# Moving the first experts' weight splits, and spreading the second expert's gate weight by two products of a constant

## What was changed

The high copies and low subtractions of the first-layer weights of experts 0 and 1 are issued at other places in their engines' programs. The gate weight of expert 1 is spread by a constant matrix `pick` (ones in rows 1 and 33), built by GpSimd at the start, times the split gate rows `cs`, instead of by products of the broadcast gate weights with the identity; it stands between the second and third tile of expert 0's second products, and in other PSUM banks. Expert 2's first-layer split is put ahead of expert 1's scaling. `low2(0)` and `turn_low(5)` change places. `diag` shares the memory of `hid`.

```diff
-        WEIGHT1 = [bank[5], bank[6]]
+        WEIGHT1 = [bank[6], bank[7]]
...
-        diag = sb("diag", [P, TAPS, P])
+        diag = hid[:, NQ, 0:TAPS * P].rearrange("p (k n) -> p k n", k=TAPS)
...
 # GpSimd, at the start
+            link(g.memset(picked[:, :], 0.0))
+            link(g.affine_select(out=picked[:, :], in_=picked[:, :], compare_op=ALU.not_equal, fill=1.0, base=-1,
+                                 pattern=[[0, P]], channel_multiplier=1))
+            link(g.affine_select(out=picked[:, :], in_=picked[:, :], compare_op=ALU.not_equal, fill=1.0, base=-33,
+                                 pattern=[[0, P]], channel_multiplier=1))
+            g.tensor_scalar(pick[:, :], picked[:, :], 1.0, 0.0, ALU.mult, ALU.add).then_inc(pick_ready, 1)
...
 # ScalarE
-            for n in range(NG - 1):
+            for n in range(4):
                 output_parts(n)
+            high1(0, 16)
+            output_parts(4)
             stream_squares(0)
             stream_squares(1)
             output_parts(NG - 1)
             a.preload_act_table_set("gelu_and_others")
+            high1(1, 16)
             turn_high(2)
...
                 if n == 3:
                     turn_high(3)
-                if n == 5:
-                    high1(0, 16)
-            high1(1, 16)
             high2(0, 16)
...
             a.copy(cs[0:EXPERTS, :], cwT).then_inc(cwT_hi, 1)
+            high1(0, 32)
             expert_high(1, 0, UPS)
-            high1(0, 32)
             expert_high(1, 1, UPS)
...
 # VectorE
             residual(4)
+            low1(0, w1_at(0))
             mlp_rows(1)
...
                 split_hidden(n)
                 if n == 0:
                     turn_low(3)
+                if n == FC + 2:
+                    low1(1, w1_at(1))
...
-            low1(0, w1_at(0))
             second_residual(0)
             second_residual(1)
             second_base(HALF_TILES[0])
-            low1(1, w1_at(1))
             second_residual(2)
...
             expert_rows(1)
+            turn_low(5)
             low2(0, w2_at(0))
-            turn_low(5)
...
             for j in range(HC, UPS):
                 expert_low(0, j, 0)
+            dve.wait_ge(cwT_hi, 1)
+            v.tensor_tensor(cs[32:SPREAD, :], cwT, cs[0:EXPERTS, :].bitcast(F32), ALU.subtract)\
+                .then_inc(cwT_lo, 1)
+            low1(0, w1_at(2))
             dve.wait_ge(weight1_done, 1)
             for j in range(UPS):
                 weigh(1, 1, j, UPS)
...
             expert_low(1, 1, UPS)
-            low1(0, w1_at(2))
             combine_rest(1)
...
             combine_rest(4)
-            dve.wait_ge(cwT_hi, 1)
-            v.tensor_tensor(cs[32:SPREAD, :], cwT, cs[0:EXPERTS, :].bitcast(F32), ALU.subtract)\
-                .then_inc(cwT_lo, 1)
...
 # TensorE
-            pe.wait_ge(ex_lo, w1_at(1))
             gate(0, bank[1])
+            pe.wait_ge(ex_lo, w1_at(0))
             for j in range(HC):
                 up(0, j, 0)
             turn(5)
+            pe.wait_ge(ex_lo, w1_at(1))
             for j in range(HC):
                 up(1, j, HC)
...
-            pe.wait_ge(up_used, MLP_UPS + 2 * UPS - 1)
-            for (h0, _), bk, tiles in zip(HALVES, WEIGHT1, HALF_TILES):
-                for k in tiles:
-                    t0, m = TILES[k]
-                    ins = mm(bk[:, t0 - h0:t0 - h0 + m], cw[0:m, k, 1:2].broadcast_to([m, P]),
-                             ident[0:m, 0:m], start=True, stop=True)
-            ins.then_inc(weight1_done, 1)
...
+            def weight1():
+                pe.wait_ge(up_used, MLP_UPS + 2 * UPS)
+                pe.wait_ge(pick_ready, 1)
+                pe.wait_ge(cwT_lo, 1)
+                for (t0, m), bk in zip(HALVES, WEIGHT1):
+                    ins = mm(bk[:, 0:m], pick[:, :], cs[:, t0:t0 + m], start=True, stop=True)
+                ins.then_inc(weight1_done, 1)
...
+                    elif start and k == 3:
+                        pe.wait_ge(cwT_copy, 2)
                     ins = down(k, e2[s], HC, s * HC, start, stop)
                     if done is not None:
                         ins.then_inc(done, 1)
+                    if start and stop and k == 1:
+                        weight1()
...
-            pe.wait_ge(cwT_copy, 2)
             down_all(0, 0, w2_at(0), start=True, stop=True, done=y0_done)
-            pe.wait_ge(scaled, UPS)
-            up_all(0, 2 * UPS, w1_at(2))
+            pe.wait_ge(ex_lo, w1_at(2))
+            for j in range(UPS):
+                if j in (1, 2):
+                    pe.wait_ge(scaled, j * HC)
+                up(0, j, 2 * UPS)
             down_all(1, UPS, w2_at(1), start=True)
             pe.wait_ge(b2_ready, 1)
-            pe.wait_ge(cwT_lo, 1)
```

More of the change, by code:

```diff
@@ L233, in build @@
         cs = sb("cs", [SPREAD, T], F32R)
+        pick = sb("pick", [SPREAD, P], F32R)
+        picked = sb("picked", [SPREAD, P])
         gs = sb("gs", [P, NT, EXPERTS])
@@ L257, in build @@
         consts, skip_ready, zeroed = sem("consts"), sem("skip_ready"), sem("zeroed")
+        pick_ready = sem("pick_ready")
         in_hi, in_lo = sem("in_hi"), sem("in_lo")
@@ L671, in stream_squares, with high1 @@
                     .then_inc(ss4_done, 1)
-            for n in range(NG - 1):
+            def high1(s, loads):
+                act.wait_ge(ld_e1[s], loads)
+                a.copy(e1_h[s][:, :, :].rearrange("p a n -> p (a n)"), w_e1[s][:, 0:EXPERT_W1])\
+                    .then_inc(ex_hi, 1)
+            for n in range(4):
                 output_parts(n)
+            high1(0, 16)
+            output_parts(4)
             stream_squares(0)
@@ L688, in gelu @@
                     .then_inc(up_used, 1)
[L690 to L693, removed]
             def high2(s, loads):
@@ L1017, in _, with low1 @@
             residual(4)
+            def low1(s, count):
+                dve.wait_ge(ex_hi, count)
+                v.tensor_tensor(e1_l[s][:, :, :].rearrange("p a n -> p (a n)"), w_e1[s][:, 0:EXPERT_W1],
+                                e1_h[s][:, :, :].rearrange("p a n -> p (a n)").bitcast(F32),
+                                ALU.subtract).then_inc(ex_lo, 1)
+            low1(0, w1_at(0))
             mlp_rows(1)
@@ L1059, in expert_rows @@
                                     ALU.subtract, ALU.mult).then_inc(rows_done, 1)
[L1061 to L1066, removed]
             def low2(s, count):
```

## The computation

```
h = tok(x)                                        # patches to 192 values, plus positions
h = h + attn(layernorm(h))                        # a state-space scan, then a gelu MLP 192 -> 768 -> 192
h = h + ffn(layernorm(h))                         # mixture of experts
# ffn:
gate_scores = x @ Wg                              # 192 -> 8
topk_scores, topk_idx = top_k(gate_scores, 2)
topk_probs = softmax(topk_scores)
y[e] = gelu(x @ W1[e] + b1[e]) @ W2[e] + b2[e]    # 192 -> 384 -> 192, each expert
out = sum over the two of topk_probs * y[topk_idx]
```

## The kernel as it stood

| | |
|---|---|
| Time, median of 3 | 154.71 us (154.38 to 154.82) |
| The profiled execution's own time, and its span | 154.15 us, 152.4 us |
| TensorE busy | 140.2 us (92%) |
| VectorE busy | 116.0 us (76%) |
| ScalarE busy | 94.8 us (62%) |
| GpSimd busy | 33.2 us (22%) |
| Share of the chain that ended last: TensorE, VectorE, ScalarE | 68%, 9%, 8% |

### Its profile

One profiled execution on the slowest core, in us unless ns is written; L12 is line 12 of the kernel. 1 busy time (PEld: TensorE's weight loads), 2 busy tenths in 40 slices (PEclk: granted clock), 3 DMA queues, 4 the chain that ended last, 5 costly groups with the idle time before them and its releaser, 6 DMA issues.

```text
span 152.4 us, 2919 instructions
## 1 busy us (share of the span) xinstructions
PE 140.2 (92%) x982; PEld 128.1 (84%) x982; DVE 116.0 (76%) x315; ACT 94.8 (62%) x222; POOL 33.2 (22%) x66
## 2 busy tenths in 40 slices
PE   6999999998779788996889998999999999999991
PEld 1888989788779767995768987999999999999990
DVE  1188997995967549989962879999777778697753
ACT  3007878899476467950139895957949495958500
POOL 7343493676077442003020000000000000000000
PEclk9999999999999999999999999999999999999999
DMA  4999930000000000000000218595160513200012
GB/s 133 409 401 405 397 124 0 0 0 9 0 0 0 0 4 0 0 0 0 2 4 0 38 70 264 159 268 171 47 183 6 127 54 110 71 0 0 4 39 77
DMA packets 6013, 13.62 MB, mean 89 GB/s; under 512 B 664, under 2 KB 1768, under 8 KB 6000
## 3 DMA queue, kind: packets, MB, share of 16 engines
q1 hardware_dynamic: 6000, 13.46, 26.5%
HBM read 13.00 MB, written 0.46 MB: 88 GB/s over the span
## 4 chain that ended last, share of the span: by engine, by line
PE 68%; DVE 9%; ACT 8%; issue 6%; DMA 4%; POOL 2%; SPq 1%; POOLq 1%; DVEq 0%; ACTq 0%
PE bank L1455 15%; PE bank L1456 7%; PE bank L1274 6%; PE bank L1276 5%; PE bank L1275 5%; PE bank L1278 5%; PE bank L1277 5%; PE bank L1234 4%; DMA pt<-in_patches_b 4%; PE bank L1305 3%; ACT hid_h L705 2%; ACT hid L687 2%; PE bank L1246 1%; PE bank L1426 1%; DVE m_l L955 1%
## 5 line engine op out<-in xcount | busy, mean ns | idle before, releaser
L1455 PE MATMUL bank<-e,hid_h 128*128 128x384 f32 (+1 forms) x120 | 34.3, 354 | 0.0
L687 ACT ACTIVATE hid<-bank,w_e 128x256 f32<-128x256 f32 (+1 forms) x48 | 23.9, 504 | 13.8 <-PE bank L1278 12.2
L1456 PE MATMUL bank<-e,hid_l 128*128 128x192 f32 (+1 forms) x120 | 30.1, 251 | 0.0
L1108 DVE TENSOR_TENSOR hid_l<-hid,hid_h 128x256 fp32r<-128x256 f32 (+1 forms) x48 | 21.1, 450 | 2.7 <-ACT hid_h L727 2.5
L1100 DVE TENSOR_TENSOR hid<-hid,pt 128x256 f32<-128x256 f32 (+1 forms) x36 | 16.1, 455 | 8.2 <-ACT hid L687 7.9
L727 ACT CAST hid_h<-hid 128x256 fp32r<-128x256 f32 (+1 forms) x48 | 19.7, 432 | 3.6 <-DVE hid L1100 3.6
L1455 PEld LDWEIGHTS bank<-e,hid_h 128*128 128x128 f32 (+1 forms) x120 | 21.2, 177 | 0.7
L1456 PEld LDWEIGHTS bank<-e,hid_l 128*128 128x128 f32 (+1 forms) x120 | 21.5, 179 | 0.0
L1274 PE MATMUL bank<-xa_h,e_h 128*128 128x256 f32 (+1 forms) x48 | 14.7, 307 | 0.9 <-issue 0.5
L1276 PE MATMUL bank<-xa_h,e_l 128*128 128x256 f32 (+1 forms) x48 | 14.2, 296 | 0.0
L1277 PE MATMUL bank<-xc,e_h 128*128 128x256 f32 (+1 forms) x48 | 14.2, 295 | 0.0
(11 more groups left out here) (226 smaller groups left out, 349.9 us busy)
## 6 DMA issues: line engine op xcount, KB each, us to landing
w_e<-in_first SPq DMA_DIRECT2D x8, 385.5 KB, 4.0
w_e<-in_second SPq DMA_DIRECT2D x8, 288.0 KB, 2.9
pt<-gate_rows SPq DMA_DIRECT2D x6, 288.0 KB, 4.8
pt<-in_patches_a SPq DMA_DIRECT2D x3, 448.0 KB, 4.2
pt<-in_patches_b SPq DMA_DIRECT2D x2, 480.0 KB, 5.8
w_m<-in_mlp SPq DMA_DIRECT2D x1, 768.0 KB, 10.1
w_in<-in_in_x SPq DMA_DIRECT2D x1, 642.0 KB, 7.3
w_m<-in_mlp SPq DMA_DIRECT2D x1, 576.0 KB, 8.6
```

The lines of the kernel that those rows point to most:

```text
L687: a.activation(hid[:, chunk, t0:t0 + m], bk[:, 0:m], ACT.Gelu, bias=bias)\
L1108: v.tensor_tensor(hid_l[:, s * HC + c, t0:t0 + m], hid[:, s * HC + c, t0:t0 + m], hid_h[:, s * HC + c, t0:t0 + m].bitcast(F32), ALU.subtract)\
L1455: mm(both, hid_h[:, chunk0 + c, t0:t0 + m], pair, start=start and c == 0, stop=False)
L1456: ins = mm(high, hid_l[:, chunk0 + c, t0:t0 + m], w[:, c, 0, :], start=False, stop=stop and c == chunks - 1)
```

## On the chip

Faster: a run takes 1.2% less time than it did.

The changed kernel takes 152.88 us (median), against 154.76 us before in the same session: a ratio of 0.9877, 95% interval 0.9856 to 0.9898, so about 1.9 us less. The forecast was 152.9 us.

The account below looks back on a forecast made before the run. The prediction took TensorE to bound this stretch, idling only where VectorE or ScalarE deliver late. Its terms, 1.35 + 0.95 - 0.5 = 1.8 us gained, gave 152.9 us, range 152.1 to 153.9.

Parts of the forecast that it names:

- The early splits: At the MLP's end: of 1.74 us of VectorE weight splits, 1.35 us gained, leaving TensorE about 0.2 us of its wait.
- The gate weights, up to expert 2's first product: At the gate weights: 1.52 - 0.3 - 0.8 + 0.53, about 0.95 us gained on TensorE.
- 0.5 us counted as given back at expert 1's third tile: Expert 1's first scaling starts two microseconds later on VectorE; its hidden splits reach TensorE's third tile perhaps 0.5 us late.
- The way to slower: Split ahead of expert 1's scaling: load 2.8 us later stalls second products as much, 155.7 us; chance of slower 0.05.

## Looking back

### Why the prediction was right

The time was forecast at 152.9 us and came out at 152.88. The main cause is the one forecast: VectorE's two weight splits (the subtractions that give the low parts of the first-layer weights of experts 0 and 1), of about 0.87 us each, no longer stand between the MLP's last hidden splits (the same subtraction for the MLP's hidden values) and the normalised rows for which TensorE waits. That wait fell from 1.53 to 0.15 us. With only these splits moved, the kernel took 153.15 us against 154.52, and its trace showed 1.39 us less up to the transpose of the rows and nothing more. With expert 1's subtraction alone put back in the changed kernel, the wait was 0.84 us and the kernel took 153.68 us. With the gate weights' part alone it took 154.11 us.

That the forecast came within 0.02 us is luck: the 95% interval of the measured gain runs from about 1.6 to 2.2 us. Point by point:

- **The early splits: 1.35 us counted, 1.37 measured.** The forecast took two splits of 0.87 us, 1.74 us, off VectorE's way to the rows, and charged some 0.3 us because one of them now stands among the hidden splits and would push those back. The sum was right, that step was not. The last hidden split was done on time: those behind the weight split caught up in two waits of 0.34 us that they had before. What was lost of the 1.74 us went elsewhere: with the splits away, VectorE waits for TensorE's second products of the MLP, 0.21 us before the second tile's sum and about 0.17 us before the third's. One split put back alone cost 0.68 us of the stretch, not 0.87, because it filled the second of these waits.
- **The gate weights, up to expert 2's first product: 0.95 us counted, 0.70 measured.** The terms were the right ones. The ten products that spread the gate weight had taken 1.45 us (1.52 was counted), the two of the constant took 0.43 (0.3 was counted), TensorE's wait for the low gate rows that VectorE subtracts was 0.77 (0.8 counted), and a wait of 0.53 us ahead of expert 2's first product went, since that expert's split now runs earlier. This gives 0.78. Most of the other 0.08 us lies right behind the constant's products, where a pair of products takes 0.36 us (90.42 to 90.78) and not 0.29 as one does ahead of them (88.49 to 88.78). By these terms the exchange of products is worth only about 0.17 us, and the rest of the 0.70 is the wait that went with expert 2's split. No run has one of the two without the other.
- **0.5 us counted as given back at expert 1's third tile, 0.21 measured.** TensorE waits there 0.23 us for VectorE's hidden splits, in the place forecast. VectorE came about as late as reckoned, but TensorE came later than reckoned, by the quarter microsecond of the point above. The two errors cancel, because VectorE decides when that tile starts: 26.95 us behind the transpose of the normalised rows, and 26.93 us with the two products moved one tile later, where TensorE got to expert 2 0.83 us sooner.
- **The way to slower**, a load landing late ahead of expert 2's split, which now precedes expert 1's scaling, did not happen: VectorE runs the gate rows' subtraction at 89.10, this split at 89.88 and the scaling at 90.75 without a gap.

Why the second half of the change gives only half a microsecond: 1.45 us of TensorE work went and 0.43 came, but TensorE isn't what paces that stretch any more. Moving the two products one tile later took the 0.77 us wait away, brought expert 2's first product 0.83 us forward, and changed the time by nothing that could be measured (152.64 us beside a kernel before of 154.52, a ratio of 0.9897 against 0.9877, with overlapping intervals). The trace shows 0.81 us of it given back in later waits for ScalarE and VectorE. What would shorten VectorE's work there was not tried.

### What to carry to other kernels

Work that depends only on loaded weights belongs in earlier waits of the engine that does it, and each such piece is worth its start-to-start time less the slack that then opens towards the next engine, here 0.68 us of 0.87. A wait seen on the busiest engine is worth its length only if the engine that it waits for isn't late again a few microseconds on: follow that engine's row of work to the next place where the two meet. Before explaining a difference of two spans, measure both traces from marks behind the loads; here 0.7 us of load landing hid more than a third of the gain.

### What the runs showed of the hardware

GpSimd's power of 2 columns (variances raised to -1/2) took 1.33 us in each trace in which it began some 0.2 us behind the start of VectorE's 128x768 subtraction of two SBUF operands, and 0.70 to 0.72 us everywhere else, beside VectorE's addition with one operand in PSUM too. The Trainium skill, page "SBUF — State Buffer", section "Who interferes with whom", says that a VectorE instruction with two SBUF inputs contends with a GpSimd instruction that reads SBUF, and that the order of issue decides which of them blocks. The traces agree: with one of the splits put back and running from 69.23 to 70.18, the power that began at 69.41 ended 0.56 us behind it. Other pairs in the trace before show either order: GpSimd's 128x108 TENSOR_TENSOR took 0.66 us and not 0.42 when it began at 43.27, 0.10 us behind such a subtraction, and a subtraction took 0.68 us and not 0.49 when it began at 43.98, 0.08 us behind GpSimd. A power ahead of the subtraction did not delay it: begun at 46.77, 0.15 us behind a power, the subtraction took 0.48 us. Here the slow power cost nothing, since VectorE itself came later still.

The start of the program up to the MLP's first product took 53.22 to 53.93 us in the profiled executions of six kernels, and four of them have the same instructions there on GpSimd and the loads' queue: a scatter of 0.7 us, as large as the effects under study.
